# A two-layer expert network on one core: the low halves of the weights taken from DRAM instead of subtracted anew for each block

**Trace summary.** How to read it: one execution, slowest core, us unless ns; L and a number is a source line. 1 busy time by engine, 2 the same in 40 slices (tenths; PEclk the granted TensorE clock), 3 DMA queues, 4 the chain that set the end, 5 groups by cost and what they waited for, 6 DMA issues and landing times.

```text
span 1628.8 us, 31262 instructions
## 1 busy us (share of the span) xinstructions
PE 1477.9 (91%) x9498; PEld 1436.4 (88%) x9498; DVE 1114.5 (68%) x3155; ACT 954.2 (59%) x2067; POOL 1166.1 (72%) x945
## 2 busy tenths in 40 slices
PE   5999888989997029999999999999999999999997
PEld 4898778878896029999999999999999999999996
DVE  3598878968887316766666666676766666667674
ACT  1577666757675116666665665666666566566663
POOL 2136767756677646887888888888888888888885
PEclk8899999989999559999999999999999999999998
DMA  1356766534553114554455455545445545455543
GB/s 39 94 136 120 112 140 110 89 72 75 88 88 76 33 49 81 102 102 103 91 103 105 94 99 103 103 94 103 103 91 103 104 95 99 103 103 94 102 103 49
DMA packets 171943, 152.94 MB, mean 94 GB/s; under 512 B 56722, under 2 KB 148753, under 8 KB 171778
## 3 DMA queue, kind: packets, MB, share of 16 engines
q0 software_dynamic: 61184, 63.62, 25.2%
q1 hardware_dynamic: 110594, 87.34, 21.7%
HBM read 56.90 MB, written 57.79 MB: 70 GB/s over the span
## 4 chain that ended last, share of the span: by engine, by line
PE 62%; DMA 0%; issue 0%; POOL 0%; SPq 0%; DVE 0%; ACT 0%; POOLq 0%
PE ps_hid L1264 30%; PE ps_y L1275 20%; PE ps_y L1277 9%; PE ps_xT L1249 4%; POOL out L1163 0%; DMA xrow<-normalized_tokens,tab 0%; DMA tab<-slot_table 0%; SPq L1132 0%; SPq L1129 0%; DVE xmain_lo L1207 0%; SPq L1137 0%; ACT xmain_hi L1172 0%; DVE xrest_lo L1208 0%; SPq L1127 0%; ACT yrow L1201 0%
## 5 line engine op out<-in xcount | busy, mean ns | idle before, releaser
L1163 POOL DMA_INDIRECT out<-yrow,tab x276 | 435.3, 1577 | 124.7 <-issue 101.1
L1275 PE MATMUL ps_y<-wout,hid_hi 128*128 128x384 f32 x1656 | 483.4, 363 | 0.0
L1151 POOL DMA_INDIRECT xrow<-normalized_tokens,tab x276 | 386.7, 1401 | 96.2 <-issue 69.0
L1228 DVE SCALAR_TENSOR_TENSOR hid_lo<-ps_hid,hid_hi 128x384 fp32r<-128x384 f32 x552 | 307.7, 557 | 197.3 <-ACT hid_hi L1193 197.3
L1277 PE MATMUL ps_y<-wout,hid_lo 128*128 128x192 f32 x1656 | 414.7, 250 | 0.0
L1193 ACT ACTIVATE hid_hi<-ps_hid 128x384 fp32r<-128x384 f32 x552 | 271.3, 492 | 221.5 <-PE ps_hid L1264 221.5
L1277 PEld LDWEIGHTS ps_y<-wout,hid_lo 128*128 128x128 f32 x1656 | 317.2, 192 | 0.0
L967 POOL DMA_INDIRECT slot_table<-entry,idx x256 | 255.9, 1000 | 84.3 <-issue 77.5
L1275 PEld LDWEIGHTS ps_y<-wout,hid_hi 128*128 128x128 f32 x1656 | 311.0, 188 | 0.0
L1201 ACT ACTIVATE yrow<-ps_y,tab 128x192 f32<-128x192 f32 x276 | 116.2, 421 | 160.7 <-PE ps_y L1277 160.7
L1264 PE MATMUL ps_hid<-xmain_hi,wmain_hi 128*128 128x384 f32 x552 | 187.7, 340 | 2.1 <-DVE xrest_lo L1208 2.1
(11 more groups left out here) (253 smaller groups left out, 2900.5 us busy)
## 6 DMA issues: line engine op xcount, KB each, us to landing
wrest<-wi_rest_all SPq DMA_DIRECT2D x92, 384.0 KB, 3.0
out<-h SPq DMA_DIRECT2D x64, 192.0 KB
normalized_tokens<-xn SPq DMA_DIRECT2D x64, 192.0 KB
p<-in_x SPq DMA_DIRECT2D x127, 64.0 KB
wo_all<-in_L_ffn_wo SPq DMA_DIRECT2D x8, 576.0 KB, 8.2
xrow<-normalized_tokens,tab POOLq DMA_INDIRECT x276, 3.4
out<-yrow,tab POOLq DMA_INDIRECT x276, 3.6
normalized_tokens<-xn SPq DMA_DIRECT2D x64, 64.0 KB
```

Of the source, the lines that this page charges most:

```text
L1151: pool.indirect_dma_start(xrow[:, b % 3, j, :], None, xs_dram, bass.IndirectOffsetOnAxis(ap=tab[:, b % 4, j, 0:1].bitcast(I32), axis=0), b ...
L1163: pool.indirect_dma_start(out, bass.IndirectOffsetOnAxis(ap=tab[:, b % 4, j, 0:1].bitcast(I32), axis=0), yrow[:, b % 2, j, :], None, bound ...
L1228: dve.scalar_tensor_tensor(hid[1][:, f, :], ps_h[:, f % 3, 0:TB], 0.0, hid[0][:, f, :].bitcast(F32), ALU.max, ALU.subtract).then_inc(h_lo, 1)
L1275: pe.matmul(ps_y[:, j, 0:2 * D], slots_f[0], wout[:, b % 2, f, :, :].rearrange("p h d -> p (h d)"), start=(f == 0), stop=False)
```

**Timings so far.**

| | before |
|---|---|
| median of three runs (lowest, highest) | 1614.74 us (1608.23, 1615.57) |
| the profiled execution's own time / span | 1630.79 us / 1628.8 us |
| TensorE matmuls busy, share of the span | 1477.9 us, 91% |
| VectorE busy | 1114.5 us, 68% |
| ScalarE busy | 954.2 us, 59% |
| GpSimd busy | 1166.1 us, 72% |
| DMA traffic | 152.94 MB |

**Task.**

```python
patches = _unfold_patches(x)                       # 128 samples, hop 64: 255 tokens per signal
h = einsum('bpd,kd->bpk', patches, W1)
h = einsum('bpk,ek->bpe', h, W2) + b2
h = h + attention(layernorm(h), memory, Wq, bq, Wk, bk, Wv, bv, Wo, bo)
xg = layernorm(h).reshape(G, S, D)                 # G = 16 groups, D = 192
gate, idx = top_k(softmax(xg @ w_router), 2)       # E = 8 experts
expert_in = einsum('gsec,gsd->egcd', dispatch, xg) # at most C slots of each expert in a group
hid = relu(einsum('egcd,edf->egcf', expert_in, wi))  # F = 768
expert_out = einsum('egcf,efd->egcd', hid, wo)
out = h + einsum('gsec,egcd->gsd', combine, expert_out)
```

**Change tried.** The low parts of `wi` rows 0 to 127 and of `wo` are made once for each expert during the first stage, in two staging tiles (a ScalarE copy, a VectorE subtraction, a store to DRAM), for `wi` and `wo` in two successive steps. In the second stage, the two VectorE subtractions of each block are gone, and SyncE issues two DRAM to SBUF transfers, of 384 KB and 576 KB, into the same double-buffered tiles. TensorE waits for the transfers and for ScalarE's high parts.

```diff
--- before.py
+++ after.py
@@ -52,11 +52,13 @@
 
 def audio_tower(nc, x, W1, W2, b2, memory, Wq, bq, Wk, bk, Wv, bv, Wo, bo, Wr, wi, wo, out):
     xs_dram = nc.dram_tensor("normalized_tokens", (B * 256 + TB, DW), F32, kind="Internal").ap()
+    lo_main = nc.dram_tensor("wi_main_low", (E * 128, F), F32, kind="Internal").ap()
+    lo_wo = nc.dram_tensor("wo_low", (E * 128, FT * D), F32, kind="Internal").ap()
     tab_dram = nc.dram_tensor("slot_table", (BLOCKS_ALL * TB, 2), F32, kind="Internal").ap()
     with ExitStack() as both:
 
         ident = both.enter_context(nc.sbuf_tensor("ident", [128, 128], F32))
-        w = ExpertWeights(nc, both, wi, wo)
+        w = ExpertWeights(nc, both, wi, wo, lo_main, lo_wo)
         lists = BlockLists(nc, both)
         with ExitStack() as ctx:
             r = Router(nc, ctx, tab_dram, lists)
@@ -282,6 +284,12 @@
             e = expert(t, 3)
             if e is not None:
                 ffn.load(sp, e)
+            e = expert(t, 9)
+            if e is not None:
+                ffn.keep_main(sp, e)
+            e = expert(t, 10)
+            if e is not None:
+                ffn.keep_out(sp, e)
             if t == 1:
                 sp.wait_ge(pads_set, 3)
                 sp.dma_start(routing.tab_dram.rearrange("(b r) w -> b (r w)", r=TB), pads[:].rearrange("b r w -> b (r w)")) \
@@ -305,6 +313,8 @@
         for i in range(2):
             sp.wait_ge(x_stored[i], 32 * (B // 2))
         sp.wait_ge(filled, 48)
+        sp.wait_ge(ffn.main_kept, 16 * E)
+        sp.wait_ge(ffn.out_kept, 16 * E)
 
     @block.gpsimd
     def _(pool):
@@ -448,6 +458,12 @@
             e = expert(t, 5)
             if e is not None:
                 ffn.high_rest(act, e)
+            e = expert(t, 7)
+            if e is not None:
+                ffn.high_main(act, e)
+            e = expert(t, 8)
+            if e is not None:
+                ffn.high_out(act, e)
 
     @block.vector
     def _(dve):
@@ -644,6 +660,12 @@
             e = expert(t, 6)
             if e is not None:
                 ffn.low_rest(dve, e)
+            e = expert(t, 7)
+            if e is not None:
+                ffn.low_main(dve, e)
+            e = expert(t, 8)
+            if e is not None:
+                ffn.low_out(dve, e)
         routing.lists(dve)
 
     @block.tensor
@@ -798,27 +820,35 @@
 
 
 
-    def __init__(self, nc, ctx, wi, wo):
+    def __init__(self, nc, ctx, wi, wo, lo_main, lo_wo):
         def sb(name, shape, dt=F32):
             return ctx.enter_context(nc.sbuf_tensor(name, shape, dt))
 
         def sem(name):
             return ctx.enter_context(nc.semaphore(name))
 
-        self.wi_dram, self.wo_dram = wi, wo
+        self.wi_dram, self.wo_dram, self.lo_main, self.lo_wo = wi, wo, lo_main, lo_wo
         self.main = sb("wi_main_all", [128, E * F])
         self.rest = sb("wi_rest_all", [128, E * F], F32R)
         self.wo = sb("wo_all", [128, E * FT * D])
         self.raw = sb("raw_rest", [128, F])
         self.rest_in = sem("raw_rest_in")
-        self.all_in = sem("expert_weights_in")
+        self.main_stage = sb("wi_main_stage", [128, F], F32R)
+        self.wo_stage = sb("wo_stage", [128, FT * D], F32R)
+        self.all_in = [sem(f"expert_weights_in_{i}") for i in range(2)]
+        self.main_hi = sem("wi_main_stage_hi")
+        self.main_lo = sem("wi_main_stage_lo")
+        self.out_hi = sem("wo_stage_hi")
+        self.out_lo = sem("wo_stage_lo")
+        self.main_kept = sem("wi_main_low_stored")
+        self.out_kept = sem("wo_low_stored")
         self.rest_hi = sem("wi_rest_hi_ready")
         self.rest_lo = sem("wi_rest_lo_ready")
 
     def load(self, sp, e):
-        sp.dma_start(self.main[:, e * F:(e + 1) * F], self.wi_dram[e, 0:128, :]).then_inc(self.all_in, 16)
+        sp.dma_start(self.main[:, e * F:(e + 1) * F], self.wi_dram[e, 0:128, :]).then_inc(self.all_in[e % 2], 16)
         sp.dma_start(self.wo[:, e * FT * D:(e + 1) * FT * D].rearrange("p (f d) -> p f d", f=FT),
-                     self.wo_dram[e].rearrange("(f p) d -> p f d", p=128)).then_inc(self.all_in, 16)
+                     self.wo_dram[e].rearrange("(f p) d -> p f d", p=128)).then_inc(self.all_in[e % 2], 16)
         wait(sp, self.rest_lo, e)
         for half in range(2):
             sp.dma_start(self.raw[64 * half:64 * half + 64, :], self.wi_dram[e, 128:192, :]).then_inc(self.rest_in, 16)
@@ -826,6 +856,33 @@
     def high_rest(self, act, e):
         act.wait_ge(self.rest_in, 32 * (e + 1))
         act.activation(self.rest[:, e * F:(e + 1) * F], self.raw[:], ACT.Copy).then_inc(self.rest_hi, 1)
+
+    def high_main(self, act, e):
+        act.wait_ge(self.all_in[e % 2], 32 * (e // 2 + 1))
+        wait(act, self.main_kept, 16 * e)
+        act.activation(self.main_stage[:], self.main[:, e * F:(e + 1) * F], ACT.Copy).then_inc(self.main_hi, 1)
+
+    def low_main(self, dve, e):
+        dve.wait_ge(self.main_hi, e + 1)
+        dve.tensor_tensor(self.main_stage[:], self.main[:, e * F:(e + 1) * F], self.main_stage[:].bitcast(F32), ALU.subtract) \
+            .then_inc(self.main_lo, 1)
+
+    def keep_main(self, sp, e):
+        sp.wait_ge(self.main_lo, e + 1)
+        sp.dma_start(self.lo_main[e * 128:(e + 1) * 128, :], self.main_stage[:].bitcast(F32)).then_inc(self.main_kept, 16)
+
+    def high_out(self, act, e):
+        wait(act, self.out_kept, 16 * e)
+        act.activation(self.wo_stage[:], self.wo[:, e * FT * D:(e + 1) * FT * D], ACT.Copy).then_inc(self.out_hi, 1)
+
+    def low_out(self, dve, e):
+        dve.wait_ge(self.out_hi, e + 1)
+        dve.tensor_tensor(self.wo_stage[:], self.wo[:, e * FT * D:(e + 1) * FT * D], self.wo_stage[:].bitcast(F32),
+                          ALU.subtract).then_inc(self.out_lo, 1)
+
+    def keep_out(self, sp, e):
+        sp.wait_ge(self.out_lo, e + 1)
+        sp.dma_start(self.lo_wo[e * 128:(e + 1) * 128, :], self.wo_stage[:].bitcast(F32)).then_inc(self.out_kept, 16)
 
     def low_rest(self, dve, e):
         dve.wait_ge(self.rest_hi, e + 1)
@@ -843,6 +900,7 @@
         self.row = sb("block_row", [1, NB], I32)
         self.wi_at = sb("block_wi_at", [1, NB], I32)
         self.wo_at = sb("block_wo_at", [1, NB], I32)
+        self.lo_at = sb("block_low_at", [1, NB], I32)
 
 
 class Router:
@@ -1068,6 +1126,7 @@
         step(dve.tensor_scalar(self.out_lists.row[:], self.cb[:], float(E * ECAP), None, ALU.min))
         step(dve.tensor_scalar(self.eb[:], self.eb[:], float(E - 1), None, ALU.min))
         dve.tensor_scalar(self.out_lists.wi_at[:], self.eb[:], float(F), None, ALU.mult)
+        dve.tensor_scalar(self.out_lists.lo_at[:], self.eb[:], 128.0, None, ALU.mult)
         dve.tensor_scalar(self.out_lists.wo_at[:], self.eb[:], float(FT * D), None, ALU.mult).then_inc(self.lists_ready, 1)
         dve.wait_ge(self.lists_ready, 1)
 
@@ -1108,10 +1167,10 @@
     x_hi = sem("xT_hi_ready")
     x_lo = sem("xT_lo_ready")
     wi_hi = sem("wi_hi_ready")
-    wi_lo = sem("wi_lo_ready")
+    wi_lo_in = [sem(f"wi_lo_in_{i}") for i in range(2)]
     wrest_in = [sem(f"wi_rest_in_{i}") for i in range(2)]
     wo_hi = sem("wo_hi_ready")
-    wo_lo = sem("wo_lo_ready")
+    wo_lo_in = [sem(f"wo_lo_in_{i}") for i in range(2)]
     h_mm = sem("hidden_made")
     h_hi = sem("hidden_hi_ready")
     h_lo = sem("hidden_lo_ready")
@@ -1127,6 +1186,11 @@
             at = sp.value_load(lists.wi_at[0:1, b:b + 1], min_val=0, max_val=(E - 1) * F)
             wait(sp, h_mm, FT * (b - 1))
             sp.dma_start(wrest[:, b % 2, :].bitcast(F32), w.rest[:, bass.ds(at, F)].bitcast(F32)).then_inc(wrest_in[b % 2], 16)
+            low = sp.value_load(lists.lo_at[0:1, b:b + 1], min_val=0, max_val=(E - 1) * 128)
+            sp.dma_start(wmain[1][:, b % 2, :].bitcast(F32), w.lo_main[bass.ds(low, 128), :]).then_inc(wi_lo_in[b % 2], 16)
+            wait(sp, y_mm, J * (b - 1))
+            sp.dma_start(wout[:, b % 2, :, 1, :].bitcast(F32), w.lo_wo[bass.ds(low, 128), :].rearrange("p (f d) -> p f d", f=FT)) \
+                .then_inc(wo_lo_in[b % 2], 16)
 
         for b in range(NB):
             row = sp.value_load(lists.row[0:1, b:b + 1], min_val=0, max_val=E * ECAP)
@@ -1207,20 +1271,6 @@
             dve.tensor_tensor(xmain[1][:], ps_x[:, 0, 0:TB], xmain[0][:].bitcast(F32), ALU.subtract)
             dve.tensor_tensor(xrest[1][:], ps_x[:, 1, 0:TB], xrest[0][:].bitcast(F32), ALU.subtract).then_inc(x_lo, 1)
 
-        def low_wi(b):
-            at = dve.value_load(lists.wi_at[0:1, b:b + 1], min_val=0, max_val=(E - 1) * F)
-            dve.wait_ge(wi_hi, b + 1)
-            dve.tensor_tensor(wmain[1][:, b % 2, :], w.main[:, bass.ds(at, F)], wmain[0][:, b % 2, :].bitcast(F32),
-                              ALU.subtract).then_inc(wi_lo, 1)
-
-        def low_wo(b):
-            at = dve.value_load(lists.wo_at[0:1, b:b + 1], min_val=0, max_val=(E - 1) * FT * D)
-            dve.wait_ge(wo_hi, b + 1)
```

(13 more changed lines are left out.)

**Effect.** Change in run time: +1.6%.

| | before | after |
|---|---|---|
| median of four runs (lowest, highest) | 1615.15 us (1608.23, 1616.30) | 1640.40 us (1639.48, 1641.68) |
| ratio, 95% interval | | 1.0162 (1.0140 to 1.0185) |
| profiled execution's span | 1628.8 us | 1637.9 us |
| DMA traffic | 152.94 MB | 251.27 MB |

The change makes the kernel slower by 25 us. The two profiled executions differ by 9.1 us only, since that of before was a long one (1630.79 us, 16 us above its median), so the stages must be compared with care.

What follows compares the result with a forecast made beforehand. The prediction took TensorE to bound the expert stage. It added 0 there, 1 us at the first block and 14 us in the first stage to 1614.7 us, giving about 1629 us, range 1615 to 1650.

Steps and rivals of the forecast that it cites:

- The expert stage gains nothing from 213 us less VectorE work: Expert stage: removing 2.32 us of VectorE work from each of 92 blocks gains 0, since TensorE sets the end.
- The streams fit beside the gathers and scatters: Expert stage: about 61 MB of added transfers, about 24 points on a DMA share of 0.50, fit; expected cost 0.
- The rival that the scatters become the pace of the blocks: Expert stage: new traffic slows scatter-adds beyond 2.6 us more, so they pace blocks; 1720 us at 1 us per block; chance 8%.
- 1 or 2 us at the first block: Start of the expert stage: TensorE loses 1 or 2 us at the first block, counted as 1 in the sum.
- The stores queue ahead of the token stores: First stage: the stores of low parts stand in the queue before the token stores; no separate size given.
- The first stage's arithmetic: 14 us shown, about half hidden in idle time: First stage: 18.5 us of VectorE subtractions and 17 us of ScalarE copies added; about 14 us expected to show.
- The waiting in series: First stage: VectorE waits for ScalarE's copy at the end of the same step, 16 times about 1 to 2.5 us.
- The halving: First stage: half of the added copy and subtraction work was expected to fall into idle time, leaving about 14 us.

**Why the prediction was right in direction and range, and short on the main term.**

The kernel takes 1640.40 us after and 1615.15 us before. The prediction said 1629, range 1615 to 1650.

**The expert stage gains nothing from 213 us less VectorE work.** Right. The prediction read TensorE, busy for 300.00 us of 300, as the bound there. From the first block's matmuls to the end it is 1025.8 us before and 1025.2 us after. With all the transfers of the change and none of its new arithmetic the kernel took 0.9981 (0.9958 to 1.0005) of the time before.

**The streams fit beside the gathers and scatters.** Right: they cost no time. The size of the load came out by luck. 24 points were expected on top of a DMA share of 0.50, and it became 0.74; but the queue with the streams grew by 30.1 points (9.9% to 40.0%), and the queue with the gathers and scatters fell by 5.6 (39.5% to 33.9%). The rival that the scatters become the pace of the blocks didn't come true: TensorE runs the same 1963 matmuls in 300 us.

**1 or 2 us at the first block.** Not seen. From the VectorE instruction that writes the list of the blocks' rows to the first block's matmuls it takes 57.0 us before and 56.2 us after, although the first gather lands in 5.9 us instead of 3.0 us on the chain.

**The stores queue ahead of the token stores.** Not seen as a cost. With the low parts made and subtracted in each block as before, the time was 1.0138 (1.0077 to 1.0199) of before without the stores of low parts and 1.0166 (1.0104 to 1.0229) with them; with the transfers alone it was 0.9981. ScalarE's wait for token stores got shorter with the change, 2.9 us instead of 23.7 us.

**The first stage's arithmetic: 14 us shown, about half hidden in idle time.** This term was mis-sized: 25 us showed. The waiting in series was foreseen, and 16 steps at 1 to 2.5 us each, 28 us in the middle, is near the added work of 8 x (0.84 + 0.96 + 1.15 + 1.36) = 34.5 us. The halving is what failed: it treats VectorE's idle time, a fifth of the stretch, as spare room for this work. In steps without a stall almost nothing was hidden: a step with the `wi` pair (ScalarE's copy and VectorE's subtraction of it) grew by 1.74 us for 0.84 + 0.96 us of work, one with the `wo` pair by 2.47 us for 1.15 + 1.36. The first `wi` pair cost 0.85 us only, so the sum is 0.85 + 7 x 1.74 + 8 x 2.47 = 32.8 us. What was given back came from elsewhere, as told below.

**Main cause of the 25 us.** ScalarE's copy and VectorE's subtraction of it stand in the same step, at the end of both engines' programs, so that each step waits for both, one after the other. VectorE waits 21.3 us for the 16 copies, and ScalarE's wait for the next step's first VectorE result grows from 14.9 to 36.6 us. The runs take it apart: with the copies alone the kernel took 0.9998 of the time before, with the subtractions alone 1.0005, with both in the same step 1.0138 (low parts not stored) to 1.0166 (stored), and with the subtraction one step later 1.0062. Either engine's work alone costs nothing that can be told from zero; both together cost 0.6% without the wait and 1.4 to 1.7% with it. By these ratios, moving the subtractions one step later takes back more than half of the 25 us, and that part is shown to be the wait of one engine for the other in the same step.

**What was given back.** The thirty steps of the first stage in which the new work stands, or which lie between, took 223.3 us in the trace of before and 245.1 us in that of after, 21.8 us more. The sixteen with a copy and a subtraction are 33.0 us longer, the fourteen others 11.3 us shorter. In the kernel before, now and then a step lasts 10 us or more, when ScalarE waits for an earlier store of normalized tokens; this wait falls from 23.7 us to 2.9 us after, which fits with slower steps giving the stores more time. That the one pays for the other is read from the traces; no run removed the token-store waits to prove it. With the subtractions alone, the same sixteen steps are 14.5 us longer, the others 14.9 us shorter, and the time of the kernel is the same. The version with the later subtraction adds 2.18 us for an expert, 17 us in all, and costs 10 us; in its profiled execution the wait for token stores was 23.8 us, as before, and how much of it was given back in its other executions stays open.

A second thing moves these steps, TensorE's clock. In the trace of after, four of the fourteen other steps ran at a mean granted clock of 0.79 and took 8.16 or 8.17 us, where the same step of other experts ran at 1.00 and took 6.76 to 6.80 us: 5.5 us together. The two kernels that make the low parts with the expert stage as before have four such steps among the thirty (stored) and two (not stored). The kernel before and those without a wait in the same step have none: there the granted clock fell, among the thirty, only in steps of 10 us or more. So a part of what the wait costs comes through the clock; no run separates it.

**Why the profiled spans differ by 9.1 us only.** From the last of these steps to the end of the loop's additions, where the change adds nothing, before took 194.3 us and after 184.5 us. The kernel with the copies alone has the instructions of before in that stretch and took 184.7 us there, in an execution of 1614.0 us span. The profiled execution of before holds some 10 us of stalls in a stretch that the change doesn't touch. The medians have the say: 25 us.

**What to carry to other kernels.**

In a software-pipelined loop, price a producer and its consumer that stand in the same step on two engines as the sum of both: here 1.74 us of 1.80 and 2.47 us of 2.51 showed in a step, although VectorE was idle for 21% of the stretch and ScalarE for 34%. Put the consumer one step later, and compare the steps' lengths one by one and not by busy shares. Before work is moved from a stage into an earlier one, ask which engine bounds the stage that it leaves: here 213 us of subtractions were free where they stood, and the 34.5 us of copies and subtractions that took their place were not. A trace of one execution can be 1% off its kernel's median; find the stretch that the change doesn't touch, and compare that first.

**What the runs showed of the hardware.**

TensorE's granted clock fell in some steps and not in others that look alike. Two steps of the kernel after, the step with length n = 14 first and that with n = 18 below it, and a stretch inside the second:

```profile
core 0: us, PE busy (x) PEld busy (x) DVE busy (x) ACT busy (x) POOL busy (x), PEclk, DMA share, GB/s
130.70:137.49 6.79, 4.70 (x31) 4.33 (x32) 6.26 (x30) 5.67 (x14) 3.79 (x4) 1.00 0.40 102
162.67:170.84 8.17, 6.08 (x29) 5.77 (x30) 6.40 (x31) 5.69 (x14) 4.68 (x5) 0.79 0.34 69
165.60:168.00 2.40, 2.40 (x10) 2.25 (x10) 1.84 (x10) 1.47 (x4) 1.93 (x2) 0.50 0.09 8
```

At 0.50, the lower of the clock's two levels (1.2 GHz of 2.4), two matmuls that otherwise took 0.53 us took 0.94 us, and VectorE waited 0.97 us for TensorE at the end of the step. TensorE had stood idle for 2.32 us a moment earlier in both steps, so that wait alone doesn't tell whether the clock falls.

GpSimd's issue of a gather got shorter when VectorE's subtractions left the expert stage. The gathers' group in the page before and in that after (busy, mean ns | idle before):

```profile
L1151 POOL DMA_INDIRECT xrow<-normalized_tokens,tab x276 | 386.7, 1401 | 96.2 <-issue 69.0
```

```profile
L1215 POOL DMA_INDIRECT xrow<-normalized_tokens,tab x276 | 288.0, 1043 | 98.3 <-issue 76.1
```

In 800:1500 us the mean is 1408 ns in the kernel that makes the low parts but still subtracts in each block, and 1045 ns in the one with the transfers alone. In the trace of before, in 800:1500 us, the 64 gathers beside which neither the `wi` nor the `wo` subtraction ran took 0.99 or 1.00 us each, and the 128 others 1.08 to 1.96 us, 1.62 us in the mean. A few of them (GpSimd, then VectorE: start us, us):

```profile
998.23 1.08 POOL L1151 DMA_INDIRECT xrow<-normalized_tokens,tab  x1 [0.30 <-issue]
999.62 1.43 POOL L1151 DMA_INDIRECT xrow<-normalized_tokens,tab  x1 [0.31 <-issue]
1001.35 1.00 POOL L1151 DMA_INDIRECT xrow<-normalized_tokens,tab  x1 [0.30 <-issue]
...
1010.15 1.88 POOL L1151 DMA_INDIRECT xrow<-normalized_tokens,tab  x1 [0.31 <-DMA out<-yrow,tab]
```

```profile
998.75 1.36 DVE L1219 TENSOR_TENSOR wout<-wo_all,wout 128x1152 fp32r<-128x1152 f32 x1
...
1009.75 1.36 DVE L1219 TENSOR_TENSOR wout<-wo_all,wout 128x1152 fp32r<-128x1152 f32 x1
```

The subtraction at 1009.75 to 1011.11 us lies over the gather that took 1.88 us; the gather at 1001.35 us ran while VectorE did nothing or read PSUM, and took 1.00 us. The Trainium skill, SBUF — State Buffer, "Who interferes with whom", says that a VectorE instruction with both inputs in SBUF contends with a GpSimd instruction that reads SBUF, and one with at most one SBUF input doesn't, outside of VectorE's 2-port modes. The trace agrees: 1.88 us against 1.00 us. The shorter issue was worth nothing here, since GpSimd doesn't bound the blocks either: its idle time ahead of the scatters rose from 124.7 to 219.9 us, 141.7 of them spent in waiting for `yrow`.
